# Norms transposed by DMA instead of TensorE, and attention scores as one full-width matmul a head

## Chip, cores and metric

The kernel runs on all 8 cores of one Trainium2 chip, each with its own part of the sequence and no traffic between cores. The metric is the device time of the slowest core, in microseconds (us), as the median of several runs. Each core has five engines with queues of their own: TensorE (PE, its weight loads PEld), VectorE (DVE), ScalarE (ACT), GpSimd (POOL) and SyncE (SP), and 16 DMA engines that serve the transfers issued from SyncE, ScalarE and GpSimd.

## What is computed

One layer on x of shape (4, 4096, 2048): a half-weighted feed-forward part, attention, and the same feed-forward part again, each on the layer norm of x and added to x. Cut to what matters:

```
x = x + 0.5 * ffn(layernorm(x))
x = x + attn(layernorm(x))
x = x + 0.5 * ffn(layernorm(x))

ffn:  h = relu(x @ W1); alpha = softmax(h @ W2)          # 8 experts
      out = sum_k alpha[k] * U[k] @ (V[k] @ x)           # rank 64 each
attn: 16 heads of 128; scores = q k^T / sqrt(128) + mask
      mask: 0 where the blocks of 64 tokens are at most 2 apart, else -1e30
      out = softmax(scores) v, then @ Wo
```

Matmuls run in bf16 with f32 sums; the norms, the softmax and x itself are f32.

## The kernel before

A core computes 16 tiles of 128 tokens (`NQ`), and a 17th (`NT`) as a neighbour for the keys. The program is built by a Python function that appends instructions to one list for each engine; each engine works its list in order. `Prog.op` makes an instruction wait for the one before it on its engine and for the tokens that it is given; `Prog.wait` puts a wait into a list; `Prog.dma` and `Prog.dma_turn` (lines 92 to 103) append a transfer, the latter one that transposes on its way, always on SyncE's list. The order of work is written out by hand: the loops over W1 groups call hooks after given groups (`at_hooks`, `run_items`), and the attention's units are spread over slots (`plan`, `between`).

First FFN (lines 504 to 753). Tiles are taken in blocks (`BLOCKS`): 0 to 4, 5 to 7, 8 to 10, 11 to 13, 14 to 16. Block 1 is split in tiles 5 and 6, and tile 7 alone. For each block there are 16 W1 groups a part (`Layer.w1`, 16 matmuls, line 373), each followed by a ReLU on ScalarE (line 380) and the logits of the group before it (line 394); then the V, z and U stretch (`Layer.vu`): V matmuls (line 425), a multiplication on VectorE (line 436), a transpose of z on TensorE (`zturn`, `transposes`, line 283) with a copy on ScalarE (line 446), U matmuls (line 457) and the addition to x on VectorE (line 462). While one block runs, the norm of the tiles of the next is made: statistics on VectorE (line 299), a power on GpSimd (line 305), and the normalized tile in bf16 on VectorE (line 317) or ScalarE (line 327), into one of five buffers `xna`. Then `Norm.turn` (line 333) transposes it: twice 8 transposes on TensorE into one of two halves of the PSUM tile `pS` (`tbank`), and twice a copy of 1024 columns on ScalarE into `xnTa` (line 340). `ln1_turn` (line 562) calls it; a buffer is given back when its last transpose is done. In block 1 the groups of tile 7 are placed from the fifteenth group on, and its turn is at hook 13 (line 648 ff.). Loads of x into `Xa` are issued by GpSimd (1 MB each, line 513), stores of x1 and of the second norm by SyncE (lines 594 and 584).

Attention (lines 756 to 943). For each of 8 pairs of heads, K, Q and V are projected in six groups of tiles (lines 694 and 704) from `xn2T`, which 17 transposing transfers fill from DRAM (`load_xn2T`, line 674). Among the projections stand 128 units, one a tile and pair: `scores`, `weights`, `turn`, `values`. `scores` issues, for each of two heads, two matmuls of 64 queries by 320 keys (line 793), which leave out the two corners of 64 by 64 that the mask hides. These corners of `pS` are filled with -1e30 once, by `mask_corners` (line 873). A maximum over both heads on VectorE (line 799) and two exponentials on ScalarE (line 802) follow; `S_ended` makes the next unit's scores wait for the second exponential, since there is one `pS`.

Output and last FFN (lines 945 to 1084). The projection by `Wo` (line 960) adds to x; then the FFN as above over groups of tiles in the order 8 to 10, 11 to 13, 14 and 15, 0 to 2, 5 to 7, 3 and 4 (`ORDER`). The norms go through two buffers `xnc` and `ln3_turn` (line 1022) into `xnTc`. V and U weights (`Vc`, `Uc`) are loaded by GpSimd as the last FFN begins.

Of the kernel before, what the change touches and what calls it, by code (L numbers as in the profile page):

```python
# [152 lines left out]
def build_nc():  # L153
# [39 lines left out]
    def view(t, off, *dims):  # L193
        return bass.AP(t, off, [[t.ap().ap[0][0], 128], *[list(d) for d in dims]])
# [95 lines left out]
    class Norm:  # L290
# [42 lines left out]
        def turn(self, b, tok, dst, place, tokens):  # L333
# [9 lines left out]
            self.xn.give(b, done)  # L343
            return end

    class Layer:


# [213 lines left out]
    def ln1_turn(t):  # L562
        if t not in norm_b:
            flush_ln()
        xnT_tok[t] = norm.turn(*norm_b[t], xnTa, place[t],
                               [first.v_done[place[t]]] if t in before else [])

    def ln2(t, then=None):
        stat[t] = norm.stats(xa(t), x_add[t])
# [75 lines left out]
    for t in range(3):  # L645
        ln2_load(t, 7 + t)
    flush_ln()
    items = [(0, e) for e in range(14)] + [(1, e) for e in range(14)]
    items += [(s, e) for e in (14, 15) for s in (0, 1)]
    hooks = at_hooks([  # L650
        (4, call(ln2_store, 0)), (7, call(ln2_store, 1)), (9, call(ln2_store, 2)),
        (9, call(ln1_half, 7)), (10, call(ln2_load, 3, 10)), (10, flush_ln),
# [106 lines left out]
    flush_ln()  # L759
    events = {}  # L760
    slot = [0]
    S_ended = [None]
    PT_ended = [first.plg_ended]
    O_ended = [banks5.ended[4]]
    banks4.ended = banks5.ended[:4]
# [7 lines left out]
    def unit(pr, t):  # L773
# [11 lines left out]
        def scores():  # L785
            p.wait("tensor", *[kq_end[(pr, g)] for g in range(g_k + 1)], q_end[(pr, GROUP_OF[t])],
                   S_ended[0])
            for h in range(2):
                for half in range(2):
                    lo = max(c0, 64 * half)  # L790
                    hi = 320 + 64 * half
                    key = (t - 1) * 128 + lo
                    tok = p.mm(lambda e, h=h, half=half, lo=lo, hi=hi, key=key: e.matmul(  # L793
                        pS[64 * half:64 * half + 64, h * 512 + lo: h * 512 + hi],
                        Qb[s][:, h * NQ * 128 + t * 128 + 64 * half:
                              h * NQ * 128 + t * 128 + 64 * half + 64],
                        Kb[s][:, h * NT * 128 + key: h * NT * 128 + key + hi - lo],
                        start=True, stop=True), last=(h == 1 and half == 1))
            mx = p.op("vector", lambda e: e.reduce_max(  # L799
                a[:, 0:2], view(pS, c0, (512, 2), (1, w)), AX.X, negate=True), tok)  # L800
            for h in range(2):
                ex = p.op("scalar", lambda e, h=h: e.activation(  # L802
                    Praw[b][:, h * 384 + c0:(h + 1) * 384],
                    pS[:, h * 512 + c0: h * 512 + 384], AF.Exp, bias=a[:, h:h + 1],
                    accum_out=a[:, 2 + h:3 + h]), mx)
            S_ended[0] = kept["ex"] = ex
# [61 lines left out]
        plan(k, scores)  # L868

    ready_after = [(0, 2), (2, 4), (4, 7), (7, 10), (10, 13), (13, 16)]  # L870
    masked = [None]

    def mask_corners():
        for h in range(2):
            p.op("vector", lambda e, h=h: e.memset(pS[0:64, h * 512 + 320: h * 512 + 384], NEG),
                 *tbank["ended"])
            masked[0] = p.op("vector", lambda e, h=h: e.memset(
                pS[64:128, h * 512: h * 512 + 64], NEG), *tbank["ended"])
        S_ended[0] = masked[0]

    def next_units(pr, g, k):
        for i, t in enumerate(range(*ready_after[g])):
            start_unit(k + 2 * i, pr, t)
# [26 lines left out]
    for pr in range(PAIRS):  # L910
        for g in range(NG):
            work = [("k", 0), ("k", 1), ("q", 0), ("q", 1)]
            work += [("v", k) for k in range(GROUPS[g][1])]
            for n, (kind, k) in enumerate(work):
                proj(kind, pr, g, k)
                if pr == 0 and g == 0:
                    if n == 3:
                        ln2(16)
                        flush_ln()
                        ln2_store(14)  # L920
                    if n == 5:
                        ln2_store(15)
                    if n == 6:
                        ln2_store(16)
                        mask_corners()
                        load_xn2T(5, last_v)
                        for q, t in (("k", 14), ("q", 15), ("v", 16)):
                            load_slab(q, 1, *x_last[t])
                if n == 0 and g == 0 and pr > 0:
                    if pr < PAIRS - 1:  # L930
                        for q in "kqv":
                            load_slab(q, pr + 1, proj_done[(pr - 1, NG - 1)])
                    else:
                        load_wo(0, proj_done[(pr - 1, NG - 1)])
                between()
            next_units(pr, g, slot[0])
            if pr == PAIRS - 1 and g == 1:
                plan(slot[0] + 6, early_o)
            if pr == PAIRS - 1 and g == 2:
                plan(slot[0] + 6, lambda: load_o(1, "sync"))  # L940
            if pr == PAIRS - 1 and g in (1, 2, 4):
                load_wo({1: 1, 2: 2, 4: 3}[g], proj_done[(pr, g)])
# [79 lines left out]
    def ln3_turn(t):  # L1022
        if t not in norm_c_b:
            flush_ln()
        xnTc_tok[t] = norm_c.turn(*norm_c_b[t], xnTc, place_c[t], [v_done_c.get(place_c[t])])

    slot_c = {t: t % 8 for t in range(8, NQ)}
    hooks = at_hooks([(0, call(ln3, 8)), (1, call(ln3, 9)), (3, call(ln3_turn, 8)),
# [116 lines left out]
```

How the kernel before makes its waits and increments, by code:

```python
                def run(e):  # L108
                    for kind, a, sem, v in lst:
                        if kind == "wait":
                            e.wait_ge(a.h, sem)
                        else:
                            ins = a(e)
                            if sem is not None:
                                ins.then_inc(sem.h, v)
```

## Time and profile before

| | us |
|---|---|
| median of 3 runs | 1876.09 (1875.85 to 1878.85) |
| the profiled execution | 1884.21 |
| its span on the slowest core (core 4) | 1882.5 |
| spans of the eight cores | 1866.1 to 1882.5 |
| TensorE busy | 1817.3 (97%) |
| VectorE busy | 814.3 (43%) |
| ScalarE busy | 477.8 (25%) |

The rows come from one execution on its slowest core. A line of a timeline gives the start and the length in us, engine, line of the kernel, operation, what is written and what is read, and how many instructions are merged; in brackets how long the engine stood idle before it, and who released it. Matmuls are pipelined, so the lengths of neighbours overlap, and what one costs is read from start to start. In the chain of waits each piece of the span is put down to what the end of the kernel waited for.

### The profile page before, as it was taken

How to read it: one execution, taken by the hardware profiler on the slowest of the kernel's cores; microseconds unless marked ns; L12 is line 12 of the kernel's file. 1: busy time of each engine (PE TensorE's matmuls, PEld its weight loads, DVE VectorE, ACT ScalarE, POOL GpSimd, SP SyncE). 2: the span in 40 equal slices, each digit the busy share in tenths (PEclk: the TensorE clock that was granted, in tenths of full speed). 3: DMA queues.
4: the chain of work that ended last, by engine and by line, in shares of the span. 5: the costliest groups of instructions: out<-in, count | busy, mean ns of one | idle time of the engine just before them, and what ended most of it. 6: DMA issues, size and time to landing. Idle time of an engine off the chain costs nothing.

```text
span 1882.5 us, 36562 instructions; the slowest of 8 cores (1866.1 to 1882.5 us)
## 1 busy us (share of the span) xinstructions
PE 1817.3 (97%) x14060; PEld 1201.9 (64%) x14116; DVE 814.3 (43%) x1514; ACT 477.8 (25%) x1083; POOL 94.9 (5%) x137
## 2 busy tenths in 40 slices
PE   4999999998999999999999999999999999999998
PEld 3866665555677777767677777765444465576556
DVE  4037457425454545545454545544113334143421
ACT  2322431211232323333232333331000021233121
POOL 2001021000000000000000000000000000010000
PEclk9999999999999999999999999999999999999999
DMA  9916235299940220404040310464970563032111
GB/s 212 184 56 210 96 121 160 76 67 149 207 81 11 45 44 13 75 12 80 8 81 11 52 38 18 96 159 160 259 264 27 109 116 135 10 126 90 68 59 54
DMA packets 78539, 180.69 MB, mean 96 GB/s; under 512 B 39200, under 2 KB 55584, under 8 KB 63904
## 3 DMA queue, kind: packets, MB, share of 16 engines
q0 software_dynamic: 12912, 86.02, 23.4%
q1 hardware_dynamic: 63552, 86.52, 16.2%
q10 hardware_dynamic: 1904, 5.81, 1.0%
q8 instruction: 114, 1.87, 0.4%
q14 instruction: 57, 0.47, 0.1%
HBM read 168.93 MB, written 59.24 MB: 121 GB/s over the span
## 4 chain that ended last, share of the span: by engine, by line
PE 88%; DMA 5%; SPq 3%; DVE 2%; ACT 1%; issue 1%; POOL 0%; DVEq 0%; ACTq 0%; POOLq 0%
PE R L704 25%; PE R L373 21%; PE R L694 13%; PE R L960 10%; PE R L425 5%; PE R L457 5%; SPq L102 3%; PE pS L793 3%; PE pL L820 2%; PE R L835 2%; PE pS L283 2%; DMA Ob<-od 2%; DMA W1a<-w 2%; DVE lnb L299 1%; DMA y<-Xc 1%
## 5 line engine op out<-in xcount | busy, mean ns | idle before, releaser
L373 PE MATMUL R<-xnTa,W1a 128*128 128x384 bf16 (+2 forms) x2048 | 253.2, 284 | 16.6 <-DMA W1a<-w 8.3
L704 PE MATMUL R<-xn2T,wkS 128*128 128x384 bf16 (+1 forms) x1536 | 253.7, 319 | 4.8 <-DMA xn2T<-xn2d 4.8
L694 PE MATMUL R<-wvS,xn2T 128*128 128x256 bf16 x2176 | 257.2, 273 | 0.0
L704 PE MATMUL R<-xn2T,wqS 128*128 128x384 bf16 (+1 forms) x1536 | 238.3, 309 | 0.0
L802 ACT ACTIVATE Praw<-pS,att 128x384 f32<-128x384 f32 (+1 forms) x256 | 146.9, 574 | 340.1 <-DVE att L799 328.0
L373 PE MATMUL R<-xnTc,W1c 128*128 128x384 bf16 (+1 forms) x1536 | 231.0, 309 | 0.0
L960 PE MATMUL R<-Wo,Ob 128*128 128x512 bf16 x1001 | 223.0, 381 | 4.4 <-DMA Ob<-od 3.2
L694 PEld LDWEIGHTS R<-wvS,xn2T 128*128 128x128 bf16 x2176 | 206.6, 98 | 30.0 <-issue 7.8
L373 PEld LDWEIGHTS R<-xnTa,W1a 128*128 128x128 bf16 x2048 | 177.3, 100 | 72.3 <-issue 17.9
L704 PEld LDWEIGHTS R<-xn2T,wkS 128*128 128x128 bf16 x1536 | 146.6, 98 | 93.8 <-issue 18.3
L704 PEld LDWEIGHTS R<-xn2T,wqS 128*128 128x128 bf16 x1536 | 146.0, 98 | 79.4 <-issue 11.8
L373 PEld LDWEIGHTS R<-xnTc,W1c 128*128 128x128 bf16 x1536 | 144.4, 98 | 65.9 <-issue 1.0
L960 PEld LDWEIGHTS R<-Wo,Ob 128*128 128x128 bf16 x1024 | 99.9, 98 | 123.7 <-issue 6.7
L799 DVE TENSOR_REDUCE att<-pS 128x2 f32<-128x768 f32 (+1 forms) x128 | 120.4, 941 | 39.1 <-PE pS L793 18.0
L299 DVE BATCH_NORM_STATS2 lnb<-Xa 128x6 f32<-128x512 f32 x136 | 94.4, 694 | 86.0 <-DMA Xa<-x 71.7
L843 DVE CAST ost<-R 128x256 bf16<-128x256 f32 x128 | 54.3, 424 | 170.4 <-PE R L835 160.0
L811 DVE TENSOR_SCALAR Pn<-Praw,att 128x384 bf16<-128x384 f32 (+1 forms) x256 | 106.5, 416 | 27.8 <-DVE Pn L811 0.5
L380 ACT ACTIVATE hTa<-R,b1T 128x128 bf16<-128x128 f32 (+2 forms) x128 | 62.3, 487 | 210.7 <-PE pL L394 171.9
L964 DVE TENSOR_TENSOR Xc<-Xc,R 128x512 f32<-128x512 f32 x64 | 44.0, 687 | 163.4 <-PE R L960 162.3
L380 ACT ACTIVATE hTc<-R,b1T 128x384 bf16<-128x384 f32 (+1 forms) x96 | 52.3, 545 | 228.7 <-PE pL L394 149.0
L407 DVE TENSOR_TENSOR lgb<-pL,B2b 128x24 f32<-128x24 f32 (+2 forms) x11 | 2.0, 182 | 249.6 <-PE pL L394 249.6
L698 ACT CAST Vb<-R 128x256 bf16<-128x256 f32 x136 | 50.6, 372 | 143.7 <-PE R L694 139.2
(76 smaller groups left out, 1500.5 us busy)
## 6 DMA issues: line engine op xcount, KB each, us to landing
x1d<-Xa SPq DMA_DIRECT2D x16, 1024.0 KB, 4.2
y<-Xc SPq DMA_DIRECT2D x16, 1024.0 KB, 4.0
Xa<-x POOLq DMA_DIRECT2D x10, 1024.0 KB, 9.0
xn2d<-xna SPq DMA_DIRECT2D x17, 512.0 KB, 5.7
W1a<-w POOLq DMA_DIRECT2D x16, 512.0 KB, 43.1
wkS<-wk POOLq DMA_DIRECT2D x8, 1024.0 KB, 10.7
wqS<-wq POOLq DMA_DIRECT2D x8, 1024.0 KB, 16.8
wvS<-wv POOLq DMA_DIRECT2D x8, 1024.0 KB, 21.2
```

Of the source, the lines that this page charges most:

```text
L102: self.queue["sync"].append(("op", lambda e: e.dma_start_transpose(dst, src), sem, 16))
L299: p.op("vector", lambda e, j=j: e.bn_stats(st[:, j * 6:j * 6 + 6], x[:, j * 512:(j + 1) * 512]), token, *free)
L373: tok = p.mm(lambda en, c=c: en.matmul(bank[:, 0:w], slot[:, off + c * 128: off + (c + 1) * 128], view(self.xnT, place * D + c * 128, (D, ...
L380: relu = p.op("scalar", lambda en: en.activation(h[:, 0:w], bank[:, 0:w], AF.Relu, bias=b1T[:, e:e + 1]), tok, cst["b1t"], *free)
L425: tok = p.mm(lambda e, c=c, o=o: e.matmul(bank[:, :], self.xnT[:, o:o + 128], self.V[:, c * 512:(c + 1) * 512], start=(c == 0), stop=(c == ...
L457: done = p.mm(lambda e, kc=kc, bank=bank, cg=cg: e.matmul(bank[:, :], zT[:, kc * 128:(kc + 1) * 128], self.U[:, kc * D + cg * 512: kc * D ...
L694: tok = p.mm(lambda e, c=c, o=o: e.matmul(bank[:, 0:256], xn2T[:, o:o + 128], wvS[s][:, c * 256:(c + 1) * 256], start=(c == 0), stop=(c == ...
L704: tok = p.mm(lambda e, c=c: e.matmul(bank[:, 0:w], wS[:, c * 256 + k * 128: c * 256 + (k + 1) * 128], view(xn2T, a * D + c * 128, (D, n), ...
L799: mx = p.op("vector", lambda e: e.reduce_max(a[:, 0:2], view(pS, c0, (512, 2), (1, w)), AX.X, negate=True), tok)
L802: ex = p.op("scalar", lambda e, h=h: e.activation(Praw[b][:, h * 384 + c0:(h + 1) * 384], pS[:, h * 512 + c0: h * 512 + 384], AF.Exp, bias ...
L811: kept["nm"] = p.op("vector", lambda e, h=h: e.tensor_scalar_mul(Pn[b][:, h * 384 + c0:(h + 1) * 384], Praw[b][:, h * 384 + c0:(h + 1) * 3 ...
L960: tok = p.mm(lambda e, h=h, o=o: e.matmul(bank[:, :], Ob[:, o:o + 128], Wo[cg][:, h * 512:(h + 1) * 512], start=(h == 0), stop=(h == 15)), ...
```

## The change

Two things are changed. `Norm` gets `turn_dma`, which transposes a normalized tile by one transposing transfer on SyncE, from its buffer in SBUF straight to its place in `xnTa` or `xnTc`, and gives the buffer back when the transfer has landed. `ln1_turn` uses it for tiles 5 to 16 (tiles 0 to 4 stay on TensorE), `ln3_turn` for all tiles but 8, 9 and 10. In block 1 all 16 groups of tiles 5 and 6 now come before those of tile 7. In the attention a unit's scores are one matmul a head, of 128 queries by 384 keys, and after them VectorE writes -1e30 over the hidden corners of both heads, one memset for each corner; `mask_corners` is gone. Tile 0 has 256 keys and one corner.

```
--- before.py
+++ after.py
@@ -343,6 +343,12 @@
             self.xn.give(b, done)
             return end
 
+        def turn_dma(self, sem, b, tok, dst, place, tokens):
+
+            end = p.dma_turn(sem, view(dst, place * D, (128, 16), (1, 128)), b[:, :], tok, *tokens)
+            self.xn.give(b, end)
+            return end
+
     class Layer:
 
 
@@ -562,8 +568,11 @@
     def ln1_turn(t):
         if t not in norm_b:
             flush_ln()
-        xnT_tok[t] = norm.turn(*norm_b[t], xnTa, place[t],
-                               [first.v_done[place[t]]] if t in before else [])
+        free = [first.v_done[place[t]]] if t in before else []
+        if t < 5:
+            xnT_tok[t] = norm.turn(*norm_b[t], xnTa, place[t], free)
+        else:
+            xnT_tok[t] = norm.turn_dma(S(f"tx{place[t]}"), *norm_b[t], xnTa, place[t], free)
 
     def ln2(t, then=None):
         stat[t] = norm.stats(xa(t), x_add[t])
@@ -645,8 +654,7 @@
     for t in range(3):
         ln2_load(t, 7 + t)
     flush_ln()
-    items = [(0, e) for e in range(14)] + [(1, e) for e in range(14)]
-    items += [(s, e) for e in (14, 15) for s in (0, 1)]
+    items = [(s, e) for s in (0, 1) for e in range(16)]
     hooks = at_hooks([
         (4, call(ln2_store, 0)), (7, call(ln2_store, 1)), (9, call(ln2_store, 2)),
         (9, call(ln1_half, 7)), (10, call(ln2_load, 3, 10)), (10, flush_ln),
@@ -759,7 +767,7 @@
     flush_ln()
     events = {}
     slot = [0]
-    S_ended = [None]
+    S_ended = [tbank["ended"][1 - tbank["at"]]]
     PT_ended = [first.plg_ended]
     O_ended = [banks5.ended[4]]
     banks4.ended = banks5.ended[:4]
@@ -785,17 +793,19 @@
         def scores():
             p.wait("tensor", *[kq_end[(pr, g)] for g in range(g_k + 1)], q_end[(pr, GROUP_OF[t])],
                    S_ended[0])
+            key = (t - 1) * 128 + c0
             for h in range(2):
-                for half in range(2):
-                    lo = max(c0, 64 * half)
-                    hi = 320 + 64 * half
-                    key = (t - 1) * 128 + lo
-                    tok = p.mm(lambda e, h=h, half=half, lo=lo, hi=hi, key=key: e.matmul(
-                        pS[64 * half:64 * half + 64, h * 512 + lo: h * 512 + hi],
-                        Qb[s][:, h * NQ * 128 + t * 128 + 64 * half:
-                              h * NQ * 128 + t * 128 + 64 * half + 64],
-                        Kb[s][:, h * NT * 128 + key: h * NT * 128 + key + hi - lo],
-                        start=True, stop=True), last=(h == 1 and half == 1))
+                tok = p.mm(lambda e, h=h: e.matmul(
+                    pS[:, h * 512 + c0: h * 512 + 384],
+                    Qb[s][:, h * NQ * 128 + t * 128: h * NQ * 128 + (t + 1) * 128],
+                    Kb[s][:, h * NT * 128 + key: h * NT * 128 + key + w],
+                    start=True, stop=True), last=(h == 1))
+
+            p.op("vector", lambda e: e.memset(
+                bass.AP(pS, 320, [[1024, 64], [512, 2], [1, 64]]), NEG), tok)
+            if j0 == 0:
+                p.op("vector", lambda e: e.memset(
+                    bass.AP(pS, 64 * 1024, [[1024, 64], [512, 2], [1, 64]]), NEG), tok)
             mx = p.op("vector", lambda e: e.reduce_max(
                 a[:, 0:2], view(pS, c0, (512, 2), (1, w)), AX.X, negate=True), tok)
             for h in range(2):
@@ -868,16 +878,6 @@
         plan(k, scores)
 
     ready_after = [(0, 2), (2, 4), (4, 7), (7, 10), (10, 13), (13, 16)]
-    masked = [None]
-
-    def mask_corners():
-        for h in range(2):
-            p.op("vector", lambda e, h=h: e.memset(pS[0:64, h * 512 + 320: h * 512 + 384], NEG),
-                 *tbank["ended"])
-            masked[0] = p.op("vector", lambda e, h=h: e.memset(
-                pS[64:128, h * 512: h * 512 + 64], NEG), *tbank["ended"])
-        S_ended[0] = masked[0]
-
     def next_units(pr, g, k):
         for i, t in enumerate(range(*ready_after[g])):
             start_unit(k + 2 * i, pr, t)
@@ -922,7 +922,6 @@
                         ln2_store(15)
                     if n == 6:
                         ln2_store(16)
-                        mask_corners()
                         load_xn2T(5, last_v)
                         for q, t in (("k", 14), ("q", 15), ("v", 16)):
                             load_slab(q, 1, *x_last[t])
@@ -1022,7 +1021,11 @@
     def ln3_turn(t):
         if t not in norm_c_b:
             flush_ln()
-        xnTc_tok[t] = norm_c.turn(*norm_c_b[t], xnTc, place_c[t], [v_done_c.get(place_c[t])])
+        free = [v_done_c.get(place_c[t])]
+        if 8 <= t < 11:
+            xnTc_tok[t] = norm_c.turn(*norm_c_b[t], xnTc, place_c[t], free)
+        else:
+            xnTc_tok[t] = norm_c.turn_dma(S(f"tc{place_c[t]}"), *norm_c_b[t], xnTc, place_c[t], free)
 
     slot_c = {t: t % 8 for t in range(8, NQ)}
     hooks = at_hooks([(0, call(ln3, 8)), (1, call(ln3, 9)), (3, call(ln3_turn, 8)),
```

## Rows read from the trace of the kernel before

**Rows 1.** The page, part 4: the chain that ended last, by engine.
```profile
PE 88%; DMA 5%; SPq 3%; DVE 2%; ACT 1%; issue 1%; POOL 0%; DVEq 0%; ACTq 0%; POOLq 0%
```

**Rows 2.** Timeline of TensorE (start us, length us): tile 5's turn and the z transposes.
```profile
121.29 1.06 PE L283 MATMUL pS<-idb,xna 128*128 128x128 bf16 x16
123.26 0.38 PE L283 MATMUL pS<-idb,zta 128*128 128x128 bf16 x4 [0.91 <-ACT xnTa L340]
```

**Rows 3.** Timeline of TensorE, last FFN: turns of tiles 14 and 15 between W1 groups.
```profile
1597.19 1.75 PE L283 MATMUL pS<-idb,xnc 128*128 128x128 bf16 x16 [2.19 <-DVE xnc L317]
1598.73 3.77 PE L373 MATMUL R<-xnTc,W1c 128*128 128x384 bf16 x16
...
1605.09 1.05 PE L283 MATMUL pS<-idb,xnc 128*128 128x128 bf16 x16
1605.98 2.76 PE L373 MATMUL R<-xnTc,W1c 128*128 128x384 bf16 x16
```

**Rows 4.** Timeline of all engines around tile 7's norm and turn, block 1.
```profile
177.28 1.91 PE L373 MATMUL R<-xnTa,W1a 128*128 128x256 bf16 x16
178.96 2.09 ACT L327 ACTIVATE xna<-Xa,lnb 128x2048 bf16<-128x2048 f32 x1 [2.79 <-POOL lnb L310]
...
181.87 1.05 PE L283 MATMUL pS<-idb,xna 128*128 128x128 bf16 x16
...
184.38 0.60 POOL L95 DMA_DIRECT2D Xa<-x  x1 [2.07 <-DVE xna L317]
184.87 1.87 PE L373 MATMUL R<-xnTa,W1a 128*128 128x128 bf16 x16 [1.95 <-ACT xnTa L340]
```

**Rows 5.** SyncE's queue, turns out of DRAM (start, time held); then all seventeen landings.
```profile
378.19 55.70 SPq L102 DMA_TRANSPOSE xn2T<-xn2d  x3
...
435.53 38.01 SPq L102 DMA_TRANSPOSE xn2T<-xn2d  x11
...
486.71 23.39 SPq L102 DMA_TRANSPOSE xn2T<-xn2d  x3
...
DMA to landing us min/median/max: 5.1/7.5/52.9
```

**Rows 6.** DMA issues (count, size, median us to landing) in 440 to 470, and 180 to 186.
```profile
xn2T<-xn2d SPq DMA_TRANSPOSE x11, 6.6
...
Xa<-x POOLq DMA_DIRECT2D x1, 1024.0 KB, 8.0
```

**Rows 7.** Timeline of TensorE in the attention: one unit's scores between projections.
```profile
807.30 2.76 PE L704 MATMUL R<-xn2T,wqS 128*128 128x384 bf16 x16
...
809.99 0.46 PE L793 MATMUL pS<-Kb,Qb 128*64 128x320 bf16 x4
...
810.38 2.77 PE L704 MATMUL R<-xn2T,wqS 128*128 128x384 bf16 x16
```

**Rows 8.** A memset's group; timelines of the first unit's scores and a tight pair's.
```profile
L875 DVE MEMSET pS<- 64x64 f32 x2 | 0.2, 112 | 0.4 <-DVE xna L317 0.2
...
456.73 0.41 PE L793 MATMUL pS<-Kb,Qb 128*64 128x192 bf16 x4 [0.98 <-DVE pS L877]
...
531.24 0.46 PE L793 MATMUL pS<-Kb,Qb 128*64 128x320 bf16 x4
534.76 0.19 ACT L802 ACTIVATION_READ_ACCUMULATOR Praw<-pS,att 128x1 f32 x1
535.57 0.46 PE L793 MATMUL pS<-Kb,Qb 128*64 128x320 bf16 x4
```

**Rows 9.** Timeline, last FFN's first group: tile 11's norm, and TensorE's first z transposes.
```profile
1523.80 1.35 DVE L317 TENSOR_SCALAR xnc<-Xc,lnb 128x2048 bf16<-128x2048 f32 x1 [0.18 <-DVE lnb L304]
...
1567.08 0.39 PE L283 MATMUL pS<-idb,ztc 128*128 128x128 bf16 x4
```

**Rows 10.** Timeline, the group of two tiles: tile 1's power, and the next group's W1.
```profile
1665.26 1.30 POOL L305 TENSOR_TENSOR lnb<-lnb,mhalf 128x1 f32<-128x1 f32 x1 [0.20 <-POOL lnb L305]
...
1699.18 5.36 PE L373 MATMUL R<-xnTc,W1c 128*128 128x384 bf16 x32
```

## The prediction

> **What bounds the kernel now.** I read the page's chain of waits first: 88% of the span is TensorE's, and DMA has 5% [rows 1]. So an instruction taken from TensorE's queue is worth its start-to-start time, wherever TensorE does not then stand waiting for what replaced it. Next I read the timeline of TensorE around the places that the diff touches, then the SyncE queue, because that is where the turns go, then the DMA landings. Three things are to be seen. A turn in a steady stretch costs TensorE 0.89 us (1605.09 to 1605.98) [rows 3]; between V and z it costs 1.97 us (121.29 to 123.26), since the z transposes wait 0.91 us until ScalarE has emptied the bank [rows 2]. A transfer that turns a tile of the same size exists already, seventeen times, out of DRAM: eleven in a row hold SyncE 38.01 us, 3.46 us each, and land 6.6 us after their issue; but three issued among weight loads hold it 55.70 us, 18.6 us each, three others 23.39 us, 7.8 us each, and the latest landed after 52.9 us [rows 5, 6]. And the four score matmuls of a unit take 0.39 us from start to start [rows 7].
>
> **The norms of the first FFN.** Twelve tiles (5 to 16) leave TensorE. Tiles 5, 6 and 10 stand in the V stretch: 3 x 1.97 = 5.9 us [rows 2]. Tiles 8, 9 and 11 to 16 stand between W1 groups: 8 x 0.89 = 7.1 us [rows 3]. Their transfers have until the next block, tens of microseconds, and the ScalarE copies that go were beside other work. On SyncE each turn is queued before stores of x1 and of the second norm; 3.46 us of issue [rows 5] delays these, and no TensorE instruction waits for them soon. The `xna` and `xnc` buffers come back only when the transfer has landed; with five buffers in the first FFN that is late for nobody.
>
> Tile 7 is another matter: it is needed in its own block. Its norm ends on ScalarE at 178.96 + 2.09 = 181.05. Before, TensorE turned it at 181.87 and began tile 7's W1 at 184.87 [rows 4]. The new order puts the two last groups of tiles 5 and 6 ahead of it, 1.91 us each, so tile 7's W1 breaks even if it begins at 184.87 + 3.8 = 188.7. Alone, a turn would land at 181.05 + 6.6 = 187.7 [rows 6]. But tile 10's load of 1 MB is issued at 184.38 and takes 8.0 us [rows 4, 6], so turn and load share the DMA engines. Bounds: 5.1 us, the shortest landing (186.2, a gain of 2.5), and 52.9 us, the longest (234.0, a loss of 45.3) [rows 5]. I take the end of that load, 184.38 + 8.0 = 192.4: a loss of 3.7 us. It is nearest to the short rows because one load meets it, not a train of them. TensorE came back slow after the old pause too (1.87 us for a W1 group of one tile), so the new one costs nothing more on that account.
>
> **The norms of the last FFN.** Thirteen tiles leave: 13 x 0.89 = 11.6 us. With tile 14's turn goes a stall too: TensorE waited 2.19 us for VectorE, and came back slow, the turn taking 1.54 us to the next start for 0.89 and the W1 group 3.77 us for the 2.76 of the same shape elsewhere [rows 3, 7]: 2.19 + 0.65 + 1.0 = 3.8 us. Nothing is late instead, since the transfer has the rest of the block. There are only two `xnc` buffers, so the norm of a third tile waits on VectorE for the first tile's landing, with the next z multiplications queued behind it. In the first group the first norm ends at 1523.80 + 1.35, its turn lands 6.6 us later, at 1531.8, and VectorE's z is wanted by TensorE at 1567.08 [rows 6, 9]; the V and U weights are being loaded then, and with the 52.9 us landing it would be 1578 + 1.35 + 0.7 against 1567.1 - 2.7, 15.7 us late. I take nothing, since there are 30 us of room. In the group of two tiles the room is smaller: the first two norms are through at about 1666.6, three turns in a row land at 1666.6 + 3 x 3.46 + 3.1 = 1680, and they are wanted at 1699.18 - 2.7 = 1696.5 [rows 5, 10].
>
> **The scores.** A unit issues two matmuls of 384 columns instead of four of 320. Sixteen of 384 columns take 2.69 us (807.30 to 809.99), 0.168 each; two make 0.336 against 0.39, so 0.054 x 128 units = 6.9 us [rows 7]. By columns alone (1280 to 768) one would hope for 0.559 - 0.336 = 0.223 us a unit, 28.5 us; the row says that the half-width matmuls already overlap. The Trainium skill has this as a rule against the change: in TensorEngine Tiling (Array Packing), under Key Properties, different tiles of the array can run matmuls in parallel. The trace agrees in part, 0.39 for 0.559; with whole overlap a unit would have been 0.28 and the change a loss. Bounds for the new pair, which no row shows: 0.336, and 0.39 (no gain) should its weight loads show.
>
> VectorE gets two memsets ahead of each maximum. One of 64 columns takes 0.112 us [rows 8]; of 128 columns at most twice that, and with 0.16 us of gap each the chain from scores to exponential grows by up to 0.76 us. What hides it is the time until the next unit's scores, which wait for that exponential: in the tightest kind of unit it ends at 534.76 + 0.19 = 534.95 and the next scores start at 535.57, 0.62 us [rows 8]. Nine of the 127 gaps are 0.62 us or less, and for seven more they are about 1.0; each of the nine then loses some 0.15 us, and a few turns of weights that had under 0.76 us lose as much again: 2 us in all (bounds: 0, and 7 should the memsets take twice as long). Left: 4.9 us. The four old memsets had held the first unit 0.98 us [rows 8]; that goes: 1.0 us.
>
> **Sum.** 5.9 + 7.1 - 3.7 + 11.6 + 3.8 + 4.9 + 1.0 = 30.6 us. The profiled execution took 1884.2 us (span 1882.5), so it would be 1853.6; the median of the runs is 1876.1, 8 us less with the same program, so I forecast 1876.1 - 30.6 = 1845.5 us.
>
> **Rivals.**
> *Tile 7 is in time.* If its turn is through before tile 10's load flows, it lands at 187.7 and gains 1.0: sum 35.3, 1840.8 us. For it: eleven turns at 3.46 us each; against: the load 3.3 us after the turn's issue.
> *Tile 7 is caught in the load.* At the 18.6 us of the three turns among weight loads [rows 5], with 3.1 us to land, it is there at 202.8 and loses 14.1: sum 20.2, 1855.9 us. For it: that stretch had loads of the same queue in flight; against: two loads there, one here.
> *Every turn out of SBUF is slow.* No row shows a turn whose source is SBUF. If each took 18.6 us alone, tile 7 would lose 14.1, and in the group of two tiles three in a row would land at 1666.6 + 55.8 + 3.1 = 1725.5 against 1696.5, losing 29.0 [rows 5, 10]: 34.3 - 43.1 = -8.8, so 1884.9 us, slower. It decides from about 16.4 us a turn on, by these two places. For it only the slow stretch speaks, against it the eleven in a row. The Trainium skill, in VectorE: DVE Perf Modes, The three transpose paths, gives TensorE 390 ns and the DMA crossbar 1309 ns for 128 x 128, and its rules say to use TensorE where PSUM will do. By that a turn would be an estimated 20.9 us and the kernel 1894 us; the trace disagrees on both, with 56 ns (0.89 us by 16) and 216 ns (3.46 us by 16).
>
> **Chances.** Forecast 0.45, in time 0.20, caught 0.23, slow turns 0.12. The range runs from 1836 (in time, and no stall by the memsets, with some microseconds on the cores that waited longer for the old ones) to 1869 (caught, with the first group's VectorE late by most of its 15.7 us); slow turns and the far end of caught stay outside. About 0.2% can be told from no change here, so faster means below 1872.3: 0.45 + 0.20 + 0.20 = 0.85; within 0.03; slower 0.12.
>
> **What would show it.** W1 groups that follow each other at 2.67 us with no gap where turns stood; turns of about 3.5 us on SyncE; TensorE waiting for `xnTa` once, at tile 7, for some 7 us; the score pair at 0.34 us; VectorE's maximum up to 0.8 us later after the scores. I am wrong if turns out of SBUF hold SyncE much longer than 3.5 us, if VectorE waits for an `xnc` buffer into the V stretch, or if TensorE waits at the scores in many units.

## The result, and the profile after

The changed kernel takes 1847.1 us (median; 1843.1 to 1853.5), the kernel before, timed beside it, 1876.1 us (1875.9 to 1878.9): ratio 0.9844, 95% interval 0.9807 to 0.9882. That is 29.0 us less, where 30.6 were forecast. All medians here are of the executions in which no die ran at a lower granted clock. The profiled execution took 1843.1 us, and its slowest core is core 0 with a span of 1841.1 us. The two profiled executions lie 41.1 us apart, more than the medians, since the one of before lies above its median and the one of after below; so the stages are compared over all eight cores.

| stage, first matmul to the next stage's first (the last FFN: to the start of its last) | before, by core | after, by core | mean change | forecast |
|---|---|---|---|---|
| first FFN | 405.1 to 417.8 us | 390.5 to 399.6 us | -15.6 | -9.3 |
| attention | 841.6 to 844.5 | 835.6 to 835.9 | -7.4 | -5.9 |
| output | 233.6 to 236.5 | 232.9 to 236.1 | -0.4 | 0 |
| last FFN | 359.3 to 364.6 | 346.5 to 346.6 | -14.6 | -15.4 |

The total for the slowest core is near its forecast, and the last FFN too. The attention comes near its number by two errors that cancel, as is shown below. The total is also helped by chance: the mean over the cores, taken over all those executions, is 1836.3 us for the change, and 1871.5 to 1873.2 us for the kernel before in the three sets of executions beside the experiments, so that a core gains some 36 us. But the slowest core lies 9.5 us above that mean in the change, and 5 to 7 us in the kernel before.

TensorE is still the chain; these are the first lines of the page's parts 1 and 4 (of before: [rows 1]).

```profile
PE 1773.4 (96%) x13460; PEld 1189.9 (65%) x13460; DVE 855.0 (46%) x1758; ACT 427.8 (23%) x1033; POOL 95.9 (5%) x137
...
PE 86%; DVE 5%; DMA 4%; ACT 2%; issue 1%; POOL 0%; DVEq 0%; ACTq 0%; POOLq 0%; SPq 0%
```

DVE has 5% of the chain where it had 2%: the chain now runs through VectorE in places. All the transfers that turn, on SyncE's queue of core 0 (duration is the time that the queue was held: ns min/median/max), answer [rows 5]:

```profile
L102 SPq DMA_TRANSPOSE xn2T<-xn2d x17: 1676/3503/25065, 364.6 to 472.7; - x17
L102 SPq DMA_TRANSPOSE xnTc<-xnc x13: 1493/3008/16629, 1499.5 to 1739.2; - x13
L102 SPq DMA_TRANSPOSE xnTa<-xna x12: 1805/2282/5094, 116.5 to 324.8; - x12
```

A turn out of SBUF holds the queue 2.28 us in the first FFN and 3.01 us in the last (medians), less than the 3.46 us out of DRAM of [rows 5].

Around tile 7 on core 0 the timeline shows (start us, length us; of before: [rows 4]):

```profile
173.75 4.14 SPq L102 DMA_TRANSPOSE xnTa<-xna  x1
...
176.22 1.91 PE L379 MATMUL R<-xnTa,W1a 128*128 128x256 bf16 x16
...
176.95 0.60 POOL L95 DMA_DIRECT2D Xa<-x  x1 [2.14 <-DVE xna L317]
...
183.85 1.86 PE L379 MATMUL R<-xnTa,W1a 128*128 128x128 bf16 x16 [5.68 <-DMA xnTa<-xna]
185.60 1.87 PE L379 MATMUL R<-xnTa,W1a 128*128 128x128 bf16 x16
```

The load of tile 10 comes 3.2 us behind the turn; the turn lands 10.0 us after its issue, and TensorE stands 5.68 us and comes back slow, at a granted clock of 0.50 (the lower level, 1.2 GHz) from 184 to 189 us. On core 3 the turn lands after 5.0 us, TensorE waits 0.69 us, and the next groups follow at the full clock:

```profile
176.70 1.05 PE L379 MATMUL R<-xnTa,W1a 128*128 128x128 bf16 x16 [0.69 <-DMA xnTa<-xna]
...
177.64 1.05 PE L379 MATMUL R<-xnTa,W1a 128*128 128x128 bf16 x16
```

Over the cores the landing took 10.0, 5.3, 5.2, 5.0, 8.8, 11.6, 5.0 and 4.9 us, and TensorE waited 5.7, 0, 1.0, 0.7, 4.5, 7.3, 0.8 and 0.6 us. The cores with the two longest waits, 0 and 5, are the two with the longest spans.

The scores between projections on core 0 (of before: [rows 7]):

```profile
802.77 2.76 PE L712 MATMUL R<-xn2T,wqS 128*128 128x384 bf16 x16
805.37 0.50 PE L845 MATMUL R<-PTs,Vb 128*128 128x128 bf16 x6
805.70 0.49 PE L798 MATMUL pS<-Kb,Qb 128*128 128x384 bf16 x2
806.03 0.98 PE L712 MATMUL R<-xn2T,wqS 128*128 128x384 bf16 x5
```

The pair takes 0.33 us from start to start, as forecast (0.336). But the projection ahead of other groups takes 2.60 us to the next start (802.77 to 805.37), where the one ahead of the scores took 2.69 in [rows 7]. And these are all of TensorE's waits in the attention, core 0 (total us, times, longest):

```profile
PE pS L798 <- ACT Praw L812: 10.9, 9, 1.5
PE pL L830 <- DVE Pn L821: 5.2, 8, 1.0
```

These are 16.1 us of waits, where 2 were forecast. Yet the stage became shorter by more than forecast, so the new scores must save far more than 6.9 us. These two disagreements are what the experiments had to settle.

### The profile page after: what moved, and what is told of

Read it like the earlier page. It is cut to its first block, busy times and chain, and to the rows that moved or that the text cites. A ratio compares the mean times of both kernels' runs of the same rounds, so it can differ in the third digit from the quotient of the medians.

```text
span 1841.1 us, 35729 instructions; the slowest of 8 cores (1830.0 to 1841.1 us)
## 1 busy us (share of the span) xinstructions
PE 1773.4 (96%) x13460; PEld 1189.9 (65%) x13460; DVE 855.0 (46%) x1758; ACT 427.8 (23%) x1033; POOL 95.9 (5%) x137
## 4 chain that ended last, share of the span: by engine, by line
PE 86%; DVE 5%; DMA 4%; ACT 2%; issue 1%; POOL 0%; DVEq 0%; ACTq 0%; POOLq 0%; SPq 0%
PE R L379 24%; PE R L712 22%; PE R L702 10%; PE R L959 10%; PE R L463 6%; PE R L431 6%; PE pS L798 2%; PE pL L830 2%; PE R L845 2%; ACT Praw L812 2%; DMA Ob<-od 2%; DMA W1a<-w 2%; DVE lnb L299 1%; DVE att L809 1%; PE pS L283 1%
## 5 line engine op out<-in xcount | busy, mean ns | idle before, releaser
L712 PEld LDWEIGHTS R<-xn2T,wqS 128*128 128x128 bf16 x1536 | 150.0, 98 | 73.5
L838 DVE COPY PTs<-pL 128x768 bf16<-128x768 bf16 (+1 forms) x128 | 70.3, 549 | 22.3 <-DVE ost L853 9.6
```

The lines of the kernel that those rows point to most:

```text
L712: tok = p.mm(lambda e, c=c: e.matmul(bank[:, 0:w], wS[:, c * 256 + k * 128: c * 256 + (k + 1) * 128], view(xn2T, a * D + c * 128, (D, n), ...
L838: PT_ended[0] = kept["pt"] = p.op("vector", lambda e: e.tensor_copy(out, src), tok)
```

## The experiments

The theory, once this profile was read: the old scores cost more than their own 0.39 us, because the array's change from full-width to half-width matmuls and back costs time before and after the group; and the memsets queue on VectorE and hold up the next scores. The rivals: the extra saving belongs to the norms or to a chance of the two executions; and the waits come from the shorter scores running ahead of ScalarE, with memsets or without. In all of these the kernel before took about 1878 us on the same chip (1879.5 for the last two). Four of the kernels below (without the memsets, with more changes of width, with the copy moved, with the corners on ScalarE) were timed in two executions each; what is read from them rests on the attention's time, which agrees over the eight cores within 0.3 us, and within 3.1 us for the one with more changes.

**The norms alone.** The change without its scores.

```diff
-                tok = p.mm(lambda e, h=h: e.matmul(
-                    pS[:, h * 512 + c0: h * 512 + 384],
...
-            p.op("vector", lambda e: e.memset(
-                bass.AP(pS, 320, [[1024, 64], [512, 2], [1, 64]]), NEG), tok)
...
+                for half in range(2):
+                    lo = max(c0, 64 * half)
+                    hi = 320 + 64 * half
...
```

> The norms by transfer as in the changed kernel, the scores as four half-width matmuls with the corners filled once, as before. Theory: both parts gain, and apart. The attention (first K projection to first Wo matmul) goes back from 835.7 to 843 us, and the time is some 1854.5 us, 7.5 above the changed kernel. Rival, the scores brought nothing and the norms all: the attention stays within 1 us of 843 but so was the changed kernel's gain elsewhere, time 1847.

Measured: 1855.0 us, ratio 0.9881 (0.9848 to 0.9914). The attention took 843.2 to 843.8 us on every core, as before, the last FFN 346.5. So what the attention gained belongs to the scores, and the last FFN's gain to the norms.

**The scores alone.** The kernel before with the new scores and memsets, its norms turned by TensorE.

```diff
-                for half in range(2):
-                    lo = max(c0, 64 * half)
-                    hi = 320 + 64 * half
...
+                tok = p.mm(lambda e, h=h: e.matmul(
+                    pS[:, h * 512 + c0: h * 512 + 384],
...
+            p.op("vector", lambda e: e.memset(
+                bass.AP(pS, 320, [[1024, 64], [512, 2], [1, 64]]), NEG), tok)
...
```

> The scores as one full-width matmul a head with two memsets a unit, the norms on TensorE as before. Theory: a unit's scores had cost TensorE more than their 0.39 us, since the matmuls around them start late when the array changes from full to half width and back (0.18 us a unit gained in all), and the memsets give 16 us of it back: attention 835.7, time 1876 - 7.5 = 1868.5. Rival, the prediction's price of 0.054 us a unit: 6.9 + 2.8 gained and 16.1 lost in the waits that the changed kernel shows, so 1882, slower than before.

Measured: 1870.1 us, ratio 0.9937 (0.9884 to 0.9990); the attention took 834.7 us (mean), with 10.0 us of waits at the scores and 5.2 at the weight turns. The scores bring some 8 us net although they add 15 us of waits. Together with the norms alone (23 us) this makes 31 us, against 29.0 for the whole change, so the two parts hardly disturb each other.

**Without the memsets.** The change with the corners left alone. This kernel leaves the mask out: the hidden keys count in the softmax.

```diff
-            p.op("vector", lambda e: e.memset(
-                bass.AP(pS, 320, [[1024, 64], [512, 2], [1, 64]]), NEG), tok)
-            if j0 == 0:
-                p.op("vector", lambda e: e.memset(
-                    bass.AP(pS, 64 * 1024, [[1024, 64], [512, 2], [1, 64]]), NEG), tok)
```

> The changed kernel without the two memsets a unit, so the hidden corners take part in the softmax. Theory: the 16.1 us in which TensorE waits at scores (10.9) and at the turns of the weights (5.2) come from the memsets alone: both waits fall under 1 us in all, the attention to 819.6, the time to 1831. Rival, the waits come from scores that are issued earlier, not from the memsets: the attention stays near 835.

Measured: 1827.6 us, ratio 0.9728 (0.9707 to 0.9749); the attention took 817.6 us. All of TensorE's waits in it, core 0:

```profile
PE pS L798 <- ACT Praw L807: 0.3, 1, 0.3
```

The memsets make the waits, all but 0.3 of the 16.1 us; ScalarE alone keeps up with the shorter scores. And this gives the worth of the matmuls: on core 0 it is 25.7 us from the norms alone (843.3 us) to this kernel; the first unit's wait for the old memsets, 3.0 us there, is in it; 22.7 us are left, 0.177 us a unit for 128 units, where 0.054 were forecast.

**More changes of width.** The kernel before, with one full-width matmul of 64 columns put between the two heads' half-width scores, so that each unit changes the width four times instead of twice.

```diff
+                if h == 0:
+                    p.mm(lambda e: e.matmul(
+                        pS[:, 384:448], Qb[s][:, t * 128:(t + 1) * 128],
+                        Kb[s][:, t * 128:t * 128 + 64], start=True, stop=True))
```

> The kernel before, with one more matmul of full width and 64 columns, into an unused part of the score tile, between the two heads' half-width scores: twice as many changes of width a unit. Theory of the change of width: its own 0.03 us and two more changes of about 0.05 us each, at least 0.13 us a unit, 17 us: attention 860. Rival, no cost in a change: 0.03 to 0.06 us a unit for the matmul and its weights, 4 to 7 us: attention 847 to 850.

Measured: 1913.7 us, ratio 1.0186 (1.0160 to 1.0212); the attention 874.6 us (mean), 31.5 more than the 843.1 before: 0.246 us a unit. A full-width matmul of 128 columns takes 0.056 us (0.89 by 16, [rows 3]), so one of 64 accounts for at most that, and the two more changes for about 0.19 us, 0.1 each. This is more than I had expected. The timeline of one unit, core 0:

```profile
799.78 0.49 PE L704 MATMUL R<-xn2T,wqS 128*128 128x384 bf16 x2
800.20 0.33 PE L793 MATMUL pS<-Kb,Qb 128*64 128x320 bf16 x2
800.46 0.20 PE L800 MATMUL pS<-Kb,Qb 128*128 128x64 bf16 x1
800.59 0.33 PE L793 MATMUL pS<-Kb,Qb 128*64 128x320 bf16 x2
800.85 2.77 PE L704 MATMUL R<-xn2T,wqS 128*128 128x384 bf16 x16
```

The unit takes 0.65 us for its 0.39, and the two full-width matmuls ahead of it 0.42, 0.21 each, for 0.16 elsewhere (2.60 by 16): part of a change is booked on the matmul before it. The Trainium skill has a rule for such changes, in TensorEngine Tiling (Array Packing), under Key Properties: changing the tiling mode drains TensorE. The trace fits it, and gives it a price here, about 0.1 us.

The rows of the weight loads (PEld) show where that time lies. First the kernel before, core 4, at the unit of [rows 7]; then the change, core 0, at the unit shown above:

```profile
807.13 2.54 PEld L704 LDWEIGHTS R<-xn2T,wqS 128*128 128x128 bf16 x16
809.99 0.14 PEld L793 LDWEIGHTS pS<-Kb,Qb 128*64 128x64 bf16 x4 [0.32 <-issue]
810.38 2.39 PEld L704 LDWEIGHTS R<-xn2T,wqS 128*128 128x128 bf16 x16 [0.25 <-issue]
```

```profile
805.65 0.15 PEld L798 LDWEIGHTS pS<-Kb,Qb 128*128 128x128 bf16 x2
805.87 2.54 PEld L712 LDWEIGHTS R<-xn2T,wqS 128*128 128x128 bf16 x16
```

Between full-width matmuls a weight load starts one matmul ahead, 0.05 us at the new scores and 0.16 at the projection behind them. At either change of width it starts with its own matmul (809.99 and 810.38 in [rows 7]), within 5 ns in all units of cores 0 and 4. A load takes 95 to 109 ns, about the price of a change. So the price can be read as a load that is no longer hidden; no run separates the two.

**One copy off VectorE.** Two explanations of the waits were left: VectorE's queue as a whole is too full in the tight stretches, or the memsets' own latency lies in the chain: at its shortest, from the second score matmul's start to the maximum, that chain takes 1.09 us with them and 0.43 without, so 0.66 us for two with their gaps. The change with the `ost` copy on ScalarE takes 0.42 us from VectorE's queue and leaves the memsets.

```diff
-            O_ended[0] = p.op("vector", lambda e: e.tensor_copy(
+            O_ended[0] = p.op("scalar", lambda e: e.copy(
```

> The changed kernel with one VectorE instruction a unit, the 0.42 us copy of the attention's values to the store buffer, moved to ScalarE. Theory A, VectorE's queue is the cause: in the tight slots the maximum and the weights of two units stand behind one another, so that two units' memsets add up; with 0.6 us less a unit in the queue, the waits at scores and turns fall from 16.1 us to under 8 and the attention from 835.7 to 824 to 829 us. Theory B, the chain from scores to exponential is simply 0.67 us longer: that chain is the same here, so the waits stay at 14 to 16 us and the attention at 834 to 836.

Measured: 1833.0 us, ratio 0.9760 (0.9730 to 0.9790); the attention 822.0 us, below what either had given. The waits, core 0:

```profile
PE pS L798 <- ACT Praw L812: 3.2, 9, 0.7
PE pL L830 <- DVE Pn L821: 0.3, 1, 0.3
```

There are nine waits at the scores again, but at a third of their length, and hardly any at the turns of the weights: it is the queue.

**The corners written by ScalarE.** The change with each memset replaced by an activation of the same corner with scale 0 and the mask as its bias.

```diff
-            p.op("vector", lambda e: e.memset(
-                bass.AP(pS, 320, [[1024, 64], [512, 2], [1, 64]]), NEG), tok)
+            def corner(off, rows):
+                ap = lambda: bass.AP(pS, off, [[1024, 64], [512, 2], [1, 64]])
+                return p.op("scalar", lambda e: e.activation(
+                    ap(), ap(), AF.Identity, bias=negc[rows:rows + 64, :], scale=0.0),
+                    tok, cst["negc"])
+            tok = corner(320, 0)
...
```

> The changed kernel with the corners written by two ScalarE activations (scale 0, bias -1e30) in place of the memsets. The chain from scores to exponential is as long as before or longer, by the ScalarE instructions' own time, but VectorE's queue is 0.67 us shorter a unit. Theory A (VectorE's queue): waits under 8 us, attention 822 to 829. Theory B (length of the chain): waits of 16 us or more, attention 835 to 845.

Measured: 1828.5 us, ratio 0.9737 (0.9705 to 0.9768); the attention 818.8 us, 1.1 from the kernel without any mask. The memsets' group in the change and the group of these writes on ScalarE (instructions, then busy us and mean ns, then the idle time before them), and then TensorE's waits, core 0:

```profile
L804 DVE MEMSET pS<- 64x128 f32 x126 | 20.8, 165 | 47.0 <-PE pS L798 18.8 <-DVE Pn L821 7.5 <-DVE PTs L838 7.2
```

```profile
L808 ACT ACTIVATE pS<-pS,negc 64x128 f32<-64x128 f32 x248 | 82.0, 331 | 113.5 <-PE pS L800 96.2 <-ACT Vb L708 0.4 <-ACT pS L808 0.4
```

```profile
PE pS L800 <- ACT Praw L818: 1.0, 2, 0.7
```

One such write costs ScalarE 331 ns, twice the 165 ns of a memset, and the chain from the scores to the maximum is no shorter (1.28 us at its shortest, for 1.09 with the memsets), and still 15 us of waits are gone. What counts is whose queue it stands in.

**Tile 10's load behind tile 7's landing.** The change with the load made to wait until tile 7's turn has landed.

```diff
-        (9, call(ln1_half, 7)), (10, call(ln2_load, 3, 10)), (10, flush_ln),
+        (9, call(ln1_half, 7)), (10, call(ln2, 3)), (10, flush_ln),
...
+        (13, lambda: load_x(10, "gpsimd", xnT_tok[7])),
```

> The changed kernel with tile 10's load waiting until tile 7's turn has landed. Theory: the cores on which TensorE waited 4.5 to 7.3 us for tile 7 are those whose turn met that load; now the turn lands about 5 us after its issue on every core, TensorE waits 1 us at most, the slow start of the next W1 groups goes too, and the slowest cores come down to the others: median 1840 to 1843 from 1847. Rival, the turn is caught by other traffic (the stores of SyncE, or the neighbour core's): some cores still wait over 4 us, time unchanged.

Measured: 1845.2 us, ratio 0.9843 (0.9809 to 0.9876), which can't be told from the change; the mean over the cores is the same too, 1836.2 us for 1836.3. The mechanism is as thought: the turn now lands after 4.7 to 5.8 us on every core, and TensorE waits 0.5 to 1.6 us for it. Core 5, which had waited 7.3 us:

```profile
179.32 1.05 PE L379 MATMUL R<-xnTa,W1a 128*128 128x128 bf16 x16 [1.55 <-DMA xnTa<-xna]
```

W1 of the second block takes 48.5 to 50.7 us, where it took 48.2 to 57.0. But in the profiled execution the slowest core was now core 2 (span 1842.7; cores 0 and 5 came to 1833.4 and 1834.0), and what it lost stands elsewhere, in the V projection of the first FFN's last block:

```profile
397.22 4.00 PE L431 MATMUL R<-Va,xnTa 128*128 128x512 bf16 x9 [4.11 <-issue]
```

After seven matmuls of sixteen TensorE stood 4.1 us with no releaser in the trace. The norms alone show the same at the same matmul, 10.0 us on core 6; the kernel without the memsets 5.4 us on core 7; the kernel with the corners on ScalarE 5.9 us on core 5. SyncE's queue then stood at three turns out of DRAM, held among two weight slabs of 1 MB. This is what the last two kernels went for. The transfers out of SBUF are not needed for it: the kernel with more changes of width, whose norms are turned by TensorE, has such a wait of 5.0 us on core 3, at a U matmul of the same block.

**Both improvements, and the turns out of DRAM behind the slabs.** The first of the two has ScalarE write the corners and loads tile 10 late. The second also makes the first turns out of DRAM wait for the Q and V slabs:

```diff
-            for e, gs in ((4, (0,)), (8, (1, 2)), (12, (3,))):
+            for e, gs in ((10, (0,)), (11, (1, 2)), (12, (3,))):
...
-                    pairs.append((e, lambda q=q, e=e: load_xn2T(q, first.w1_done[(blk, e - 1)])))
+                    pairs.append((e, lambda q=q, e=e: load_xn2T(
+                        q, first.w1_done[(blk, e - 1)], slab_tok[("q", 0)], slab_tok[("v", 0)])))
```

> The corners on ScalarE and tile 10's load behind tile 7's landing, in one kernel. The parts are 1828.5 us with the corners on ScalarE, and no change from the late load alone. Theory: the slowest core of the first FFN is set elsewhere, so again 1828 us (1825 to 1831); tile 7's transfer lands 4.7 to 5.8 us after its issue and TensorE waits for it at most 1.6 us on every core. Rival: with the waits at the scores gone, the caught tile 7 is what sets the slowest core, and the late load now gives 3 to 5 us: 1824 us.

> As the kernel with the corners on ScalarE and the late load, and besides the first turns out of DRAM wait on SyncE until the first Q and V weight slabs (1 MB each) have landed, instead of running among them. Before, these three turns held SyncE 36 to 57 us, and in some executions one core's TensorE stood 4 to 10 us in the first V group of the last block of the first FFN, after seven matmuls of sixteen, with no releaser in the trace, while a packet of the instruction queue was under way. Theory: the turns that are held up among the slabs also hold up the fetch of TensorE's instructions. Then the first three turns hold SyncE some 10 to 15 us, no core has such a wait, the first FFN lasts 391 to 397 us on every core, and the time is 1822 to 1827 us. Rival: these waits have nothing to do with the transfers; then one or two cores have them still and the time is 1825 to 1831 us. If the turns come too late for the K projections, TensorE waits for xn2T and the time is over 1831 us.

Measured: 1826.5 us, ratio 0.9724 (0.9703 to 0.9745), and 1824.9 us, ratio 0.9706 (0.9691 to 0.9721). Neither can be told from the other or from the corners on ScalarE alone. SyncE's queue (start, time held), core 0, in the change and in the last kernel:

```profile
364.58 36.48 SPq L102 DMA_TRANSPOSE xn2T<-xn2d  x3
...
402.32 37.04 SPq L102 DMA_TRANSPOSE xn2T<-xn2d  x11
```

```profile
381.81 42.75 SPq L102 DMA_TRANSPOSE xn2T<-xn2d  x14
```

So it is the slabs that hold these turns up: on core 0 12.2 us each among them, 3.05 us each behind them. The first FFN takes 392.3 to 396.9 us in the last kernel. Its trace has no unreleased wait at V, but the trace with the slabs in the way (390.5 to 396.9 us) has none either, so the times don't tell whether the held turns caused these waits.

The packets of the instruction queues say more. The traces of all these kernels hold eleven such waits in this block, of 0.3 to 10.0 us, and each ended 1.3 to 1.8 us after a packet of an instruction queue had ended. With the new norms, one such packet starts 35 to 37 us before TensorE gets to the eighth V matmul, on every core. The next one started 14.1 to 16.4 us before on all eight cores of the last kernel, but anywhere from 16.5 us before to 3.7 us after in the seven kernels with turns among the slabs. So the waits look like waits for instructions, and the late packets go with the held turns. Neither is shown: the trace doesn't name what a packet holds, and the last kernel has one trace.

## Why the prediction was right, and where it was not

*Turns taken from TensorE: right.* The stretch of V, z and U with two turns went from 39.6 to 35.8 us (mean of the cores; 3.9 forecast), the one with one from 23.3 to 21.4 (1.97). W1 of the third and the fourth block, three turns each, went from 45.7 to 42.8 (2.67). The last FFN lost 14.6 us of 15.4.

*Turns out of SBUF: the rival fell, but for one turn a core.* In the first FFN they hold SyncE 2.28 us (median), 143 ns for each 128 x 128, and not 18.6. The Trainium skill's 1309 ns for the DMA crossbar (VectorE: DVE Perf Modes, The three transpose paths) would make an estimated 20.9 us a turn; the trace disagrees by a factor of nine. Yet the first turn of the last FFN, which runs beside the loads of the V and U weights, held the queue 14.7 to 16.7 us and landed after 18.7 to 22.0 us on the eight cores, where I had taken 6.6. It is the maximum of `xnTc` in the answer above. So a turn out of SBUF can be slow too, as those out of DRAM among the slabs are.

*The two `xnc` buffers: right, with half of the room used.* VectorE waits for that first landing in the last FFN, core 0 (total us, times, longest; [rows 9, 10] had the room):

```profile
DVE xnc L317 <- DMA xnTc<-xnc: 15.8, 2, 15.4
```

TensorE has no wait for VectorE there: the only one that its trace lists from the first W1 on is 3.3 us for `zTc`. The 30 us of room covered the 13.5 to 16.8 us that VectorE waited on the eight cores.

*Tile 7: the mechanism right, the one landing wrong.* The forecast's landing, at the end of tile 10's load, lies 11.3 us after the issue; core 5 took 11.6. On cores 0 and 5 W1 of the second block got about 1 us longer (54.1 to 55.1, 56.0 to 57.0), where two turns less and a loss of 3.7 made +1.9; on core 4, caught too, it got 2.1 us shorter. On the five cores where the turn was in time it got 3.7 to 6.9 us shorter, more than the rival's gain of 1.0 and the 1.8 of two turns. Core 3 shows why: its turn landed after 5.0 us, not 6.6, so that TensorE waited 0.7 us where the old turn and its wait had taken 3.0 ([rows 4]). And TensorE did not come back slow after so short a pause, where in the kernel before it had, on core 3 too:

```profile
176.95 1.05 PE L373 MATMUL R<-xnTa,W1a 128*128 128x128 bf16 x16 [1.96 <-ACT xnTa L340]
...
177.90 1.71 PE L373 MATMUL R<-xnTa,W1a 128*128 128x128 bf16 x16
...
179.48 1.87 PE L373 MATMUL R<-xnTa,W1a 128*128 128x128 bf16 x16
...
181.21 1.19 PE L373 MATMUL R<-xnTa,W1a 128*128 128x128 bf16 x16
...
182.26 1.05 PE L373 MATMUL R<-xnTa,W1a 128*128 128x128 bf16 x16
```

These groups took 1.58, 1.73 and 1.05 us to the next start for 0.92: 1.6 us. With 2.3 for the wait and 1.8 for two turns that makes 5.7 for the 5.4 measured. I had taken the slow return as given; it went with the pause. The step that failed is the single landing for all cores. It took 4.9 to 11.6 us from the issue, and two of the three cores that are caught are the slowest. Over the eight cores this W1 got 3.3 us shorter where +1.9 was forecast, which is most of what the stage gained beyond its forecast. That is not the only thing that makes a core the slowest, as the late load showed.

*The scores: the term was mis-sized, 6.9 us for 22.7.* I took the old group as its own 0.39 us from start to start and did not look at its neighbour. The sign of it stood in [rows 7] itself: the projection ahead of the scores took 2.69 us to the next start, and I used it as the price of sixteen full-width matmuls. Without half-width scores behind it the same takes 2.60 us, so 0.09 us of the change of width was on the projection's account. Every unit of core 0 shows it: the last matmul ahead of the scores takes 0.149 us to their start where it takes 0.056 in the change (128 columns), or 0.255 for 0.162 (384 columns). I also set whole overlap of the half-width matmuls (0.28 us a unit) aside because the row said 0.39; with two changes at 0.1 us on top it would be 0.48, near the 0.51 that the runs give (0.33 + 0.177). That the overlap is whole is worked out, not shown. The first unit's wait was mis-sized too, 1.0 us from core 4's row; on the other seven cores it was 2.8 or 2.9.

*The stalls: 2 us for 16.1.* The places were right: eight of the nine waits at the scores stand at eight of the nine units whose gap was 0.62 us or less in the kernel before, and the ninth at the second unit. But each was priced at 0.15 us and took 1.2 on average, and eight turns of weights took 0.65 each. The chain that I had laid held only the unit's own two memsets. The timeline of core 0 at such a place:

```profile
823.32 0.95 DVE L821 TENSOR_SCALAR Pn<-Praw,att 128x384 bf16<-128x384 f32 x2
823.47 0.49 PE L798 MATMUL pS<-Kb,Qb 128*128 128x384 bf16 x2
...
824.44 0.42 DVE L724 TENSOR_SCALAR Qb<-R 128x256 bf16<-128x256 f32 x1 [0.17 <-DVE Pn L821]
825.04 0.42 DVE L853 CAST ost<-R 128x256 bf16<-128x256 f32 x1 [0.17 <-DVE Qb L724]
825.69 0.17 DVE L804 MEMSET pS<- 64x128 f32 x1 [0.23 <-DVE ost L853]
826.03 0.17 DVE L807 MEMSET pS<- 64x128 f32 x1 [0.17 <-DVE pS L804]
826.29 0.96 DVE L809 TENSOR_REDUCE att<-pS 128x2 f32<-128x768 f32 x1
...
828.93 0.48 PE L798 MATMUL pS<-Kb,Qb 128*128 128x384 bf16 x2 [1.14 <-ACT Praw L812]
```

The memset that could start 0.3 us after the scores starts 2.2 us after them: VectorE is still at the unit before, which its own memsets have made late. A mean wait of 1.2 us is more than the 0.66 us that one unit's memsets cost, and the longest, 1.5, is more than twice that. So the delays of neighbouring units add up while VectorE has no idle time between them; the runs with the copy or the corners moved show that it is the queue. Adding the waits to the kernel without memsets makes 833.4 us of attention for the measured 835.7; 2.3 us are in no wait that the trace lists.

*The sum.* The range held the time, and the forecast was 1.6 us off. But of the attention's -7.4 us I had the reasons wrong: 16 us more gain and 14 us more waits, and they cancel. The first FFN's mean gain, 15.6, is larger than the 9.3 forecast, while the slowest core moves less than the mean: a core gained some 36 us on average, and the slowest 29.0. That the forecast met the slowest core this closely is luck.

## What to carry to other kernels

Price an instruction from the start of the one before it to the start of the one after it, and compare both neighbours with the same shape elsewhere: here a cost of changing the array's width was booked on the one before. Where only the slowest core is timed, look at the mean over the cores as well: it moved by another amount. An instruction added to an engine with room on average is priced in the tightest stretch by the whole queue of that engine, over as many units as follow each other without idle time, and it may be cheaper on an engine where it takes twice as long. Corners written by ScalarE, with the rest of the change, gave 1825 to 1829 us, 1% below the change itself.

## What the runs showed of the hardware that was not expected

- A change between full-width and half-width matmuls costs TensorE about 0.1 us (0.246 us a unit for two more and a 64-column matmul; 0.177 for two less). At a change the weight load starts with its matmul instead of one matmul ahead.
- A turning transfer out of SBUF holds the queue 2.28 us for 128 x 2048 in the first FFN (median), out of DRAM 3.05 to 3.46 in a row. Out of DRAM among two loads of 1 MB it is 6 to 19 us on average (three turns in 18.5 to 57.4 us); out of SBUF beside the V and U weights' loads it was 14.7 to 16.7 us.
- A load of 1 MB issued 3.2 us behind a turn delays its landing on some cores and not on others of the same execution (4.9 to 11.6 us).
- TensorE stands up to 10 us in V or U of the last block with no releaser in the trace, on some cores of some executions, and goes on 1.3 to 1.8 us after a packet of an instruction queue has ended; what makes such a packet late is open.
